# The first of eight pairs of samples, multiplied by halves of x, with its mixing moved into the second pair

### Which function is being tuned?

```python
# x: (128, 128, 1024); subjects, adapter_idx: one number per sample
w = L0_weights[subjects]                          # (128, 128, 128)
x = x + einsum('bct,bcd->bdt', x, w)              # mixes the channels of a sample
H = einsum('btd,od->bto', x, W)                   # W: 1024 x 1024, for all samples
xa = einsum('btd,brd->btr', x, A[adapter_idx])    # rank 16
delta = einsum('btr,bor->bto', xa, Bm[adapter_idx]) * scalings[adapter_idx]
out = x + H + delta
```

### What does the change do?

The first pair's eight products are taken in another order: both products of B11, both of B12, then those of B21 and B22 by left block. All four blocks of u are accumulated at once, the fourth (C22) in the two banks that are otherwise those of the mixing; so the mixing of the first pair's u follows in the second pair. B11 and B12 are loaded, and their tables made, in quarters and no longer in halves. The rank columns of B12's slot carry the second half of P7's rank part, so that only P1's rank columns are still multiplied by themselves. The lists of ScalarE, VectorE, GpSimd and the loads are put in new orders, copies of the first pair's z move into the second pair, the pair's last block of u has a place of its own, and the matmuls on the identity at the start go from 17 to 13. The diff, cut to its core:

```diff
-WARM_UP = 17
+WARM_UP = 13
+PIECES = {"B11": [(0, 1), (1, 2), (2, 3), (3, 4)], "B12": [(0, 1), (1, 2), (2, 3), (3, 4)], "B21": [(0, 2), (2, 4)], "B22": [(0, 2), (2, 4)]}
-DIRECT = [[("P1", "B11", "b"), ("P7", "B11", "c"), ("P2", "B21", "b"), ("P4", "B21", "c"),
-           ("P1", "B12", "a"), ("P2", "B22", "a"), ("P7", "B12", "b"), ("P4", "B22", "b")],
-          [("P1", "B11", "c"), ("P2", "B21", "c"), ("P7", "B11", "a"), ("P4", "B21", "a"),
+DIRECT = [[("P1", "B11", "b"), ("P7", "B11", "c"), ("P1", "B12", "a"), ("P7", "B12", "z"),
+           ("P2", "B21", "b"), ("P2", "B22", "a"), ("P4", "B21", "c"), ("P4", "B22", "z")],
+          [("P1", "B11", "b"), ("P2", "B21", "b"), ("P7", "B11", "a"), ("P4", "B21", "a"),
            ("P1", "B12", "c"), ("P2", "B22", "c"), ("P7", "B12", "b"), ("P4", "B22", "b")]]
+        acc["z"] = z_ps
         def quads(group, g):
             if g == 0:
-                return quad_columns(0, 4, 0)
+                return quad_columns(0, 2, 0) if group == 0 else quad_columns(3, 4, 2)
...
             load_x("A11", 0)
-            for h in range(2):
+            for h in range(4):
                 load_m("B11", h)
             load_x("A21", 0)
+            load_m("B12", 0)
+            load_m("B12", 1)
+
+            sp.wait_ge(a_started, 2)
+            load_m("B12", 2)
+            load_m("B12", 3)
             load_x("A12", 0)
             load_m("B21", 0)
-            sp.wait_ge(a_started, 2)
             load_m("B21", 1)
+            load_m("B22", 0)
+            load_m("B22", 1)
             load_x("A22", 0)
...
+            def save_first_r_part():
+                dve.wait_ge(first_done, plain_done(0, "P7", "B12"))
+                nc.vector.tensor_copy(r_sum[:, 0, :], acc_rank("z")).then_inc(first_r_part_saved, 1)
...
             def mix_u(name, g, pieces=1):
                 if i < 2:
-                    pe.wait_ge(stack_lo_ready[i], COPIES // 2)
+                    pe.wait_ge(u_lo_ready["C22"], 1)
...
             def plain_pairs():
                 open_clock()
-                for q in range(4):
+                for q in range(6):
                     plain_product(0, q)
                 mix_r(0, 0)
-                plain_product(0, 4)
+                plain_product(0, 6)
+                plain_product(0, 7)
+                mix_r(1, 0)
+                plain_product(1, 0)
                 mix_u("C11", 0)
-                plain_product(0, 5)
-                mix_r(1, 0)
-                plain_product(0, 6)
+                plain_product(1, 1)
                 add_rank("C11", 0)
                 mix_u("C21", 0)
-                plain_product(0, 7)
+                plain_product(1, 2)
                 add_rank("C21", 0)
+                mix_r(0, 1)
                 mix_u("C12", 0)
-                plain_product(1, 0)
+                plain_product(1, 3)
                 add_rank("C12", 0)
                 mix_u("C22", 0)
-                plain_product(1, 1)
+                plain_product(1, 4)
                 add_rank("C22", 0)
-                plain_product(1, 2)
-                mix_r(0, 1)
-                plain_product(1, 3)
+                mix_r(1, 1)
                 mix_u("C11", 1)
-                plain_product(1, 4)
-                mix_r(1, 1)
+                plain_product(1, 5)
                 add_rank("C11", 1)
-                plain_product(1, 5)
                 mix_u("C21", 1)
                 plain_product(1, 6)
                 add_rank("C21", 1)
                 plain_product(1, 7)
```

More of the change, by code:

```diff
@@ L144, in cond_resid_kernel @@
         z_ps = ctx.enter_context(nc.psum_tensor("z_ps", [P, 2, BANK], F32))
+        acc["z"] = z_ps
         ids_landed = sem("ids_landed")
-        m_landed = {b: [sem(f"{b}_landed{h}") for h in range(2)] for b in BLOCKS_M}
+        m_landed = {b: [sem(f"{b}_landed{h}") for h in range(len(PIECES[b]))] for b in BLOCKS_M}
         x_landed = sems("x_landed", BLOCKS_X)
@@ L199, in r_mix_bank @@
         def r_mix_bank(s, g):
-            return acc["ca"[s]][:, 0, SPARE:SPARE + P] if g else z_ps[:, s, 0:P]
+            if g < D:
+                return acc[DIRECT_ACCUMULATOR[g][("C11", "C21")[s]]][:, 0, SPARE:SPARE + P]
+            return acc["ca"[s]][:, 0, SPARE:SPARE + P]
         def before_last(s, g):
@@ L235, in m_block, with m_piece, pieces, parts_up_to @@
             return m_raw[:, BLOCKS_M.index(name), h * HK:(h + 1) * HK, :]
+        def m_piece(name, i):
+            return m_raw[:, BLOCKS_M.index(name), slice(*PIECES[name][i]), :]
+        def pieces(p):
+            return PIECES[{"P1": "B11", "B12": "B12"}.get(p, "B22")]
+        def parts_up_to(p, k):
+            return [a <= k for a, _ in pieces(p)].count(True)
         TABLE_SOURCE = {"P1": "B11", "P2": "B21", "B12": "B12", "P3": "B22", "P5": "B11", "P7": "B12", "P6": "B22", "P4": "B21"}
@@ L257, in u_part @@
                 return m_hi[:, PRODUCTS.index("P6") - RANKED, 2 * (m - 1) + part, :]
+            if m == U_RING:
+                return m_lo[:, PRODUCTS.index("P6"), part, :]
             return u_first[:, part, :] if i == 0 else u_rest[:, i - 1, part, :]
@@ L330, in _ @@
             load_x("A11", 0)
-            for h in range(2):
+            for h in range(4):
                 load_m("B11", h)
             load_x("A21", 0)
+            load_m("B12", 0)
[3 more added lines that the diff above has]
+            load_m("B12", 3)
             load_x("A12", 0)
             load_m("B21", 0)
-            sp.wait_ge(a_started, 2)
             load_m("B21", 1)
+            load_m("B22", 0)
+            load_m("B22", 1)
             load_x("A22", 0)
[L340 to L353, removed]
+            for g in (1, 2):
+                for name in ("A11", "A12", "A21", "A22"):
+                    load_x(name, g)
+            for name in FIRST_BLOCKS:
+                store_z(name, 0)
             for name in FIRST_BLOCKS[:3]:
@@ L419, in bias_m @@
                 pool.wait_ge(m_landed[name][h], 16)
-                for k in range(h * HK, (h + 1) * HK):
+                for k in range(*PIECES[name][h]):
                     tile = m_raw[:, BLOCKS_M.index(name), k, k * P:(k + 1) * P]
@@ L456, in _ @@
             gather_g(0)
+            for i in range(4):
+                bias_m("B12", i)
             bias_m("B21", 0)
@@ L505, in split_table @@
                 if p == "P6":
-                    for m in range(1, U_RING):
+                    for m in range(1, U_RING + 1):
                         act.wait_ge(z_done[FIRST_BLOCKS[m]], 1)
-                for h in halves:
-                    wait_table_source(act, p, h)
-                    nc.scalar.copy(table(p)[0][:, h * HK:(h + 1) * HK, :], m_block(TABLE_SOURCE[p], h)).then_inc(table_hi[p], 1)
+                for i in parts or range(len(pieces(p))):
+                    wait_table_source(act, p, i)
+                    at = slice(*pieces(p)[i])
+                    nc.scalar.copy(table(p)[0][:, at, :], m_raw[:, BLOCKS_M.index(TABLE_SOURCE[p]), at, :]).then_inc(table_hi[p], 1)
             def save_p1(g):
@@ L547, in split_quads @@
                 if 1 <= g <= D and group == 0:
-                    act.wait_ge(first_done, PLAIN * (g - 1) + len(FIRST_LEFTS))
+                    act.wait_ge(first_done, max(plain_done(g - 1, *DIRECT_LAST[c]) for c in ("C11", "C21")))
                 elif g > D:
@@ L557, in split_quads, with split_first_quads @@
                 nc.scalar.copy(cols[:, :, RANK:QUAD], raw).then_inc(quad_hi_ready[group], 1)
-            def split_first_quads(i):
-                act.wait_ge(first_done, plain_done(1, ("P1", "P2")[i], ("B11", "B21")[i]))
+            def split_first_quads(i, g):
+                act.wait_ge(first_done, plain_done(g, ("P1", "P2")[i], ("B11", "B21")[i]))
                 cols, raw = first_quads(i)
@@ L583, in split_r @@
                         act.wait_ge(first_done, block_done(g, "C11"))
-                    source = acc_rank("c" if g else "b")
+                    source = acc_rank(DIRECT_ACCUMULATOR[g]["C11"] if g < D else "c")
                 else:
@@ L618, in first_pair @@
                 split_left(1)
+                split_table("B12", (0, 1))
+                split_quads(0, 0)
+                split_quads(1, 0)
+                split_table("B12", (2, 3))
                 split_left(2)
-                split_quads(0, 0)
                 split_table("P2")
+                split_table("P5", (0,))
+                split_table("P3")
                 split_left(3)
-                split_table("B12", (0,))
                 split_g(0)
@@ L626, in first_pair @@
                 split_r(0, 0)
-                split_table("B12", (1,))
-                split_table("P3")
+                split_first_quads(1, 0)
+                split_table("P5", (1,))
+                split_u("C12", 0)
+                fill_stack(0, 0)
+                split_left(4)
+                split_b(0, 0)
+                split_quads(0, 1)
                 split_r(1, 0)
-                fill_stack(0, 0)
```

(125 more changed lines are left out.)

77 lines of the change are left out of this document (43 added, 34 removed).

### Where does the old version spend its time?

The page is one execution under the profiler, slowest core; times in us unless marked ns, Lnnn a source line. Parts: engine busy times, 40 slices in busy tenths (PEclk is TensorE's granted clock), DMA queues, the critical chain, the costliest instruction groups (busy, mean ns, idle before and its releaser), DMA issues.

```text
span 230.8 us, 4641 instructions; the slowest of 8 cores (227.8 to 230.8 us)
## 1 busy us (share of the span) xinstructions
PE 216.8 (94%) x1629; PEld 207.1 (90%) x1629; DVE 153.7 (67%) x243; ACT 112.1 (49%) x210; POOL 105.9 (46%) x100
## 2 busy tenths in 40 slices
PE   7899799879999999999999998999999999999991
PEld 7789689869999999999999998999899989999880
DVE  1636937999997257884589549754778558852850
ACT  3545609556526364444455544452654444643351
POOL 3739831318906708462665445571836274300000
PEclk9999979999999999999999999999999999999997
DMA  6999610457013580076505850168106930450113
GB/s 179 290 319 327 228 28 9 174 198 204 11 48 114 139 280 17 3 217 163 215 1 182 169 208 37 38 195 316 46 0 209 262 125 3 136 182 3 45 45 139
DMA packets 13862, 31.79 MB, mean 138 GB/s; under 512 B 2064, under 2 KB 2064, under 8 KB 13840
## 3 DMA queue, kind: packets, MB, share of 16 engines
q1 hardware_dynamic: 10368, 20.98, 27.7%
q0 software_dynamic: 3328, 10.50, 15.9%
q10 hardware_dynamic: 144, 0.02, 0.1%
HBM read 23.09 MB, written 8.39 MB: 136 GB/s over the span
## 4 chain that ended last, share of the span: by engine, by line
PE 68%; issue 4%; DVE 3%; ACT 2%; DVEq 0%; ACTq 0%
PE acc_a L1036 22%; PE acc_c L1036 18%; PE acc_b L1036 16%; PE z_ps L1170 7%; PE z_ps L1177 3%; ACT b_now L576 2%; PE acc_b L1014 1%; DVE m_raw L759 1%; DVE chain L785 1%; PE acc_a L1150 1%; PE acc_c L1150 1%; DVE left_lo L738 0%; DVE u_first L798 0%; PE acc_c L1170 0%; ACT chain L611 0%
## 5 line engine op out<-in xcount | busy, mean ns | idle before, releaser
L1036 PE MATMUL acc_a<-m_lo,left_hi 128*128 128x256 f32 x176 | 36.0, 286 | 0.0
L820 DVE SCALAR_TENSOR_TENSOR b_now<-b_raw,b_now 64x1024 fp32r<-64x1024 f32 x16 | 23.4, 1465 | 10.4 <-ACT b_now L576 10.1
L1036 PE MATMUL acc_c<-m_lo,left_hi 128*128 128x256 f32 x144 | 28.8, 281 | 0.0
L1036 PE MATMUL acc_c<-m_quad,left_hi 128*128 128x256 f32 (+1 forms) x136 | 27.8, 286 | 0.0
L1036 PEld LDWEIGHTS acc_a<-m_lo,left_hi 128*128 128x128 f32 x176 | 27.8, 194 | 0.0
L376 POOL DMA_INDIRECT a_raw<-a_rows,rows x16 | 20.6, 1290 | 15.6 <-DVE m_quad L804 10.0
L1036 PE MATMUL acc_c<-m_quad,left_lo 128*128 128x256 f32 (+1 forms) x136 | 27.7, 285 | 0.0
L576 ACT ACTIVATE b_now<-b_raw 128x1024 fp32r<-128x1024 f32 x16 | 18.4, 1154 | 18.3 <-PE z_ps L1177 18.3
L1036 PE MATMUL acc_b<-m_lo,left_hi 128*128 128x256 f32 x136 | 27.2, 281 | 0.0
L738 DVE TENSOR_TENSOR left_lo<-x_in,left_hi 128x512 fp32r<-128x512 f32 x32 | 23.9, 759 | 3.7 <-issue 1.8
L376 POOL DMA_INDIRECT b_raw<-b_rows,rows x16 | 18.0, 1123 | 15.2 <-DVE b_now L820 12.5
(11 more groups left out here) (126 smaller groups left out, 514.8 us busy)
## 6 DMA issues: line engine op xcount, KB each, us to landing
x_in<-x SPq DMA_DIRECT2D x32, 256.0 KB
out<-z_out SPq DMA_DIRECT2D x27, 256.0 KB
m_raw<-wt SPq DMA_DIRECT2D x8, 512.0 KB, 9.4
out<-s_sum SPq DMA_DIRECT2D x4, 256.0 KB
a_raw<-a_rows,rows POOLq DMA_INDIRECT x16
g_raw<-w,rows POOLq DMA_INDIRECT x16
b_raw<-b_rows,rows POOLq DMA_INDIRECT x16
out<-chain SPq DMA_DIRECT2D x1, 256.0 KB
```

Source lines behind the costliest of these rows:

```text
L820: nc.vector.scalar_tensor_tensor(low, b_raw[P // 2:P, s, 0:O], b_raw[P // 2:P, s, O:O + 1], low, ALU.mult, ALU.subtract)\
L1036: done = mm(cols, part[:, n % LEFT_RING, k, :], rhs, start=starts and k == 0 and part is left_hi and side is hi, stop=k == KH - 1 and part ...
```

### What were the times without the change?

| | before |
|---|---|
| time, median of three runs | 232.09 us (232.06 to 233.09) |
| profiled execution: time, span of its slowest core | 232.87 us, 230.8 us |
| spans of its eight cores | 227.8 to 230.8 us |
| TensorE busy | 216.8 us, 94% |
| VectorE busy | 153.7 us, 67% |
| ScalarE busy | 112.1 us, 49% |
| GpSimd busy | 105.9 us, 46% |

### What did the forecast say?

TensorE, busy 94% of the span, was taken as the bound; 6.5 us removed, part given back waiting on VectorE, summed to 232.1 less 4.1, so 228.0 us, range 225.2 to 231.2 us.

### Faster or slower?

Run time went up by 2.4%.

The changed kernel takes 238.19 us (median of four executions, 237.94 to 242.0), the kernel before, beside it, 232.58 us (232.06 to 233.09). The ratio is 1.0238, with a 95% interval of 1.0198 to 1.0278: 2.4% slower, about 5.5 us. Executions in which one die ran slower than the other are left out of this ratio and of all that follow.

The account below looks back on a forecast made before the run.

Parts of the forecast that it names:

- The mixing of u is only moved: First pair's mixing of u on TensorE: moved to a later place, with no cost counted in the sum.
- nothing later than the second pair changes: Rest of the kernel after the second pair: no further gain or loss expected there.
- The idle 2.07 us and the slow stretch of 1.6 us: TensorE, middle of first pair: idle ahead of mixing C11, then about eight slow pairs of matmuls at clock 0.87; both removed.
- About 1 us at the start: TensorE's first product, waiting for B11's low part until 8.70 us: about 1 us saved, since B11 comes in quarters.
- The 16 rank matmuls, 1.8 us: TensorE: 16 of the 24 separate rank matmuls, 0.11 us apart, removed, saving 1.8 us.
- VectorE is late for the second pair's third product, by 2 to 3 us, at about 45 us: VectorE reaches that product's m_quad columns at about 45 us, some 2 to 3 us after TensorE asks.
- 4 to 5: TensorE's lead in us at the second pair's third product, against 52.37 us before, with 2.1 us of work still owed.
- way to the other side: Second-pair wait on VectorE past 4 us, lowering the clock, and B12 and B21 each 1.5 us late: about 233.5 us.
- gain of 6.5: Total removed on TensorE in us: idle 2.07, slow stretch 1.6, rank matmuls 1.8, about 1 at the start.

### Why was the prediction wrong?

The main cause of the outcome is that moving the first pair's mixing into the second pair made two waits bind that had stood in the lists without cost. The split of C11, the second pair's first block of u, waits for a rank product of the first pair, because blocks of u three apart are taken to share a place; that rank product now runs directly ahead of the mixing that needs the split. TensorE stands 1.96 us, and the matmuls behind it then run about 1.6 us longer, at about half their rate. And the stores of the first pair's z come later, hold up two sums on GpSimd for 9.77 and 3.58 us, and with them the third pair's g and, behind that on ScalarE, the split of b: TensorE stands 2.02 and 1.24 us. With the first wait taken out the changed kernel took 235.2 us, with the third pair's g put ahead of the sums 235.41, with both 231.78 us (0.9975 of the kernel before, 0.9937 to 1.0012), against 238.19 us unedited; the same edits in the kernel before changed nothing (0.9994).

**"The mixing of u is only moved."** This step, put at no cost, failed first, and it cost about 6.4 us. The matmuls were only moved, but what they release moved with them: the rank products that free places of u, the copies of z, the stores, and the room for the sums. The prediction followed the data that each mixing needs and not what waits for the mixing to be over. Its forecast that nothing later than the second pair changes was right within 0.8 us: the changed kernel was 5.75 us behind when the third pair began and 5.0 us at the end.

**The idle 2.07 us and the slow stretch of 1.6 us, taken as removed.** They were read from the slowest core, and stood so on two of the eight (cores 3 and 5). On the other cores of the kernel before, the idle time at that place, ahead of the mixing of C11, was 0.62 to 1.70 us and the granted clock after it stayed at 1.00, as in core 0's timeline of the kernel before:

```profile
29.46 0.94 PE L1170 MATMUL z_ps<-u_first,g_now 128*128 128x512 f32 x3 [0.62 <-issue]
```

So the two numbers hold for the slowest core; with them gone, another core ends last.

**"About 1 us at the start."** On the pages' cores it was none: the first product did start earlier, at 7.03 us and not 8.70, but two waits for quarters of B11, 0.71 and 0.25 us, and one of 0.31 us behind them followed, and the second product started at 11.86 us against 11.80 before. On the eight cores it was there: the second product started at 11.74 to 11.88 us, before at 11.80 to 14.33, which is 1.3 us earlier on the mean. Core 3, with the longest span before, was the one core with nothing to gain at the start, and it had one of the two longest idle times; the prediction added both. With each core's own idle time and late start taken off, and 1.6 us more from cores 3 and 5, the longest span falls from 230.8 to 227.2 us (core 1: 229.8 less 1.01 and 1.60), an estimate from one execution. The idle time, the slow stretch and the start were worth 3.6 us together and not 4.7, mis-sized by about 1.1 us.

**The 16 rank matmuls, 1.8 us.** They are gone: eight of them are left in the changed kernel, 0.11 us apart, where 24 stood.

**VectorE is late for the second pair's third product, by 2 to 3 us, at about 45 us.** The mechanism was right and the place half right: TensorE waited 2.59 us one mixing earlier, for the low parts of r and of C21, and then 1.15 us at the product itself, which started at 47.83 us. That is 3.7 us returned, and the lead there was 2.4 us, not 4 to 5 (by the prediction's own numbers, 52.37 less 45 and 2.1, it would have been 5.3). What its sum left out is the clock behind such a wait, which it had only on its way to the other side: with both chains cut all eight cores stood 2.33 to 2.62 us at that mixing, and ran at 0.91 in the stretch from 29.5 to 47.5 us, an estimated 1.6 us more. With both chains cut and VectorE's list eased as well the kernel took 232.09 us (0.9991): TensorE then waited 1.28 and 1.72 us for VectorE, and six cores ran at 0.86 behind the second of these. So the new order by itself brought nothing that the runs can measure. How much a lighter load on VectorE would have brought wasn't tried.

**The way to the other side** was put down to a longer wait on VectorE with a lower clock, and to late B12 and B21, and at 233.5 us; its own terms (4 and 1.6 us, and twice 1.5, against a gain of 6.5) give 234.2. The waits for pieces of B12 and B21 were 0.82 us and less. The lower clock came, from 47.5 to 59.6 us at 0.86, but VectorE was busy only 4.07 us of those 12.10: it waited itself.

The Trainium skill, page "Perfetto Trace Analysis", section "Optimization Strategy", advises to go from a gap to the semaphore that ended it and to the instruction that updates it. The traces here agree with a limit: the last link of each gap was VectorE (r_lo, b_now), and the cause stood three to five links behind it, on TensorE itself and on the stores of z.

### What carries over to other kernels?

When a group of instructions is moved later, list what waits for its end (buffers freed, stores, whoever stands behind such a wait in an engine's list), and not only what it needs; a rule that frees a ring's place should be checked for whether the old and the new block share that place at all. An engine that idles while another one waits for it, as VectorE did here for 2.73 and 3.89 us, is a link of a chain and not too slow: follow the chain back until a wait turns up that guards nothing, or an instruction that stands behind one it does not need. And before a gap on the page's core is put into the sum, look whether the other cores have it, since the metric falls only as far as the next core.

### What did the runs show of the hardware?

TensorE's clock did not fall after every idle time of the same length. In the changed kernel core 1 idled 2.59 us at 38.52 us and went on at a granted clock of 1.00, and 1.96 us at 53.16 us was followed by eight pairs of matmuls 0.42 to 0.46 us apart, not 0.24. On core 6 of the same execution the wait of 2.34 us at the first place was followed by a stretch of 0.81. With both edits all eight cores idled 2.33 to 2.62 us at that place and all eight had 0.91 in the stretch around it; in the changed kernel three of the eight had a lowered clock there, after 2.33 and 2.34 us, and five did not, after 2.33 to 2.59 us. So taking out one wait can give back its idle time and leave the slow stretch to another wait, as on core 2 with the wait of the splits alone taken out, where the clock was 0.91 in the stretch before and 1.00 in the one behind. The Trainium skill, page "TensorE: Matmul & The Clock Gate", section "What's actually happening", gives two rates, 1.2 and 2.4 GHz; the two spacings agree with that.
